# Cross attentions: statistics of eight tiles first, and the last keys and values computed in pieces between the first score pieces

### What does this kernel compute?

```python
x = x + mamba(layernorm(x))
x = x + cross(layernorm(x), ctx, ctx, mask, ...)    # L0_xattn, masked
x = x + bitffn(layernorm(x))
x = x + self_attention(layernorm(x))
x = x + cross(layernorm(x), ctx, ctx, ...)          # L1_xattn, no mask
x = x + attention_and_experts(layernorm(x))

def cross(query, key, value, mask, wq, bq, wk, bk, wv, bv, wo, bo):
    q, k, v = heads(query @ wq + bq), heads(key @ wk + bk), heads(value @ wv + bv)
    score = einsum('bhqd,bhkd->bhqk', q, k)
    score = where(mask, score, -inf)
    out = einsum('bhqk,bhkd->bhqd', softmax(score / sqrt(16)), v)
    return merge(out) @ wo + bo
```

### What does the change do?

VectorE takes the statistics of eight tiles and their coefficients first, then the statistics of the other 24, whose coefficients come after the first queries are taken. ScalarE normalizes the first batch item right after the first group of keys. TensorE computes the keys per half of the output and the values per group of two items; the last group of keys and the last four of values come between the first eight score pieces. The SyncE queue shifts queries between the shifts of keys. The product of the value bias with wo comes before the last of these score pieces. The work itself is the same, except that the coefficients are computed in two parts.

```diff
@@ -1044,6 +1044,7 @@
     NH2 = len(HALVES)
     QB = 4
     CHUNKS = B // 4
+    EARLY = 8
 
     with Stage(nc, kind) as st:
         sb, ps, sem = st.sb, st.ps, st.sem
@@ -1056,7 +1057,6 @@
             mask8, mask8T = sb("mask8", [P, NT, NK], U8), sb("mask8T", [NK, B, S], U8)
             maskb, maskTb = sb("maskb", [P, NT, NK], BF16), sb("maskTb", [NK, B, S], BF16)
         bias_k, bias_q = sb("bias_k", [P, 2, DC]), sb("bias_q", [P, DC])
-        pad = sb("pad", [P, 1])
         stats = sb("stats", [P, NT, 6])
         veps, guess, tmp, r1, shift = (sb(n, [P, NT]) for n in ("veps", "guess", "tmp", "r1", "shift"))
         kT = [sb(f"kT{a}", [P, DC, B * NK]) for a in range(2)]
@@ -1102,7 +1102,8 @@
             if masked:
                 sp.dma_start(whole(mask8), A["c0_mask"]).then_inc(mask_loaded, 16)
                 sp.dma_start(whole(mask8T), A["c0_maskT"]).then_inc(mask_loaded, 16)
-            for b in range(CHUNKS):
+            def shift_keys(b):
+
                 sp.wait_ge(kT_taken, (b + 1) * DC)
                 there = kT[1][:, :, b * KB:(b + 1) * KB]
                 sp.dma_start(there[0:112, :, :], kn[b % 2][16:P, :, :]).then_inc(k_moved[b], 16)
@@ -1127,7 +1128,9 @@
                             sp.dma_start(q[a][i % QB][16:P:32, c, t * P:(t + 1) * P], topT[e:P:32, :]).then_inc(top_moved, 16)
 
             for i in range(3):
+                shift_keys(i)
                 shift_queries(i)
+            shift_keys(3)
             move_tops(0)
             def write_out(i):
 
@@ -1184,17 +1187,16 @@
                     nc.scalar.activation(kn[b % 2][:, m, :], ps_t[:, m, 0:KB], ACT.Identity,
                                          bias=bias_k[:, 1, m:m + 1], scale=half[:, 1:2]).then_inc(kT_taken, 1)
 
-            def take_values(b):
-
-                for n in (2 * b, 2 * b + 1):
-                    act.wait_ge(v_ps, n + 1)
-                    nc.scalar.activation(V[:, 2 * n:2 * n + 2, :, 0:HD],
-                                         ps_t[0:NK, 2 + n % 2, :].rearrange("p (b h e) -> p b h e", b=2, h=NH),
-                                         ACT.Identity).then_inc(v_taken, 1)
+            def take_values(n):
+
+                act.wait_ge(v_ps, n + 1)
+                nc.scalar.activation(V[:, 2 * n:2 * n + 2, :, 0:HD],
+                                     ps_t[0:NK, 2 + n % 2, :].rearrange("p (b h e) -> p b h e", b=2, h=NH),
+                                     ACT.Identity).then_inc(v_taken, 1)
 
             def normalized(i):
 
-                act.wait_ge(coef_ready, 1)
+                act.wait_ge(coef_ready, 1 if i < EARLY // LT else 2)
                 after(act, turned, i - 1)
                 for t in range(LT):
                     n = i * LT + t
@@ -1238,21 +1240,26 @@
                                      ACT.Identity).then_inc(aoT_ready, 1)
 
             act.wait_ge(bias_ready, 1)
-            for b in range(2):
-                take_keys(b)
-                take_values(b)
+            take_keys(0)
             normalized(0)
+            take_values(0)
+            take_values(1)
+            take_xnT(0)
             normalized(1)
-            take_xnT(0)
-            take_keys(2)
+            take_keys(1)
             take_values(2)
+            take_values(3)
             take_xnT(1)
             normalized(2)
+            take_keys(2)
+            take_values(4)
+            take_xnT(2)
+            take_values(5)
+            normalized(3)
             take_keys(3)
-            take_values(3)
-            take_xnT(2)
-            normalized(3)
             take_top(0)
+            take_values(6)
+            take_values(7)
             for i in range(B + 1):
                 if i < B:
                     exps(i, 0)
@@ -1282,11 +1289,23 @@
                     ins = nc.vector.tensor_scalar(bias_k[:, a, c:c + 1], bk[:, c:c + 1], half[:, a:a + 1],
                                                   half[:, 2 + a:3 + a], ALU.mult, ALU.add)
             ins.then_inc(bias_ready, 1)
-            layer_norm_stats(nc, ch, X, NT, stats, mv, pad)
-            inverse_root(nc, ch.link, mv, NT, veps, guess, tmp, r1)
-            ch.link(nc.vector.scalar_tensor_tensor(out=shift[:, :], in0=mv[:, :, 0], scalar=-1.0, in1=r1[:, :],
-                                                   op0=ALU.mult, op1=ALU.mult))
-            nc.vector.memset(pad[:, :], 0.0).then_inc(coef_ready, 1)
+            def tile_stats(lo, hi):
+
+                for t in range(lo, hi):
+                    (ch.mark if t < hi - 1 else ch.link)(nc.vector.bn_stats(stats[:, t, :], X[:, t, :]))
+
+            def coefficients(lo, hi):
+
+                for t in range(lo, hi):
+                    (ch.mark if t < hi - 1 else ch.link)(nc.vector.bn_aggr(mv[:, t, :], stats[:, t, :]))
+                m, v, g, w, r = mv[:, lo:hi, :], veps[:, lo:hi], guess[:, lo:hi], tmp[:, lo:hi], r1[:, lo:hi]
+                inverse_root(nc, ch.link, m, hi - lo, v, g, w, r)
+                nc.vector.scalar_tensor_tensor(out=shift[:, lo:hi], in0=m[:, :, 0], scalar=-1.0, in1=r, op0=ALU.mult,
+                                               op1=ALU.mult).then_inc(coef_ready, 1)
+
+            tile_stats(0, EARLY)
+            coefficients(0, EARLY)
+            tile_stats(EARLY, NT)
             dve.wait_ge(loaded, NLOAD)
             ch.link(nc.vector.tensor_scalar(bias_q[:, :], bq[:, :], SCALE, None, ALU.mult))
             for c in range(DC):
@@ -1351,16 +1370,18 @@
 
             dve.wait_ge(zeroed, 1)
             take_q(0)
+            coefficients(EARLY, NT)
             take_q(1)
             tops(0, 0)
             tops(0, 1)
             take_q(2)
             tops(0, 2)
-            dve.wait_ge(bias_ps, 1)
-            nc.vector.tensor_tensor(bo[:, :], bo[:, :], ps_o[:, 0:D], ALU.add).then_inc(bo_ready, 1)
             tops(0, 3)
             for n in range(len(STEPS)):
                 tops(1, n)
+                if n == 2:
+                    dve.wait_ge(bias_ps, 1)
+                    nc.vector.tensor_tensor(bo[:, :], bo[:, :], ps_o[:, 0:D], ALU.add).then_inc(bo_ready, 1)
             for i in range(B + 1):
                 for n in range(len(STEPS)):
                     if i + 3 < B and n == 3:
@@ -1380,26 +1401,23 @@
 
         @block.tensor
         def _(pe):
-            def keys(b):
-
-                if b:
-                    pe.wait_ge(kT_taken, b * DC)
-                for m in range(DC):
+            def keys(b, m):
+
+                after(pe, kT_taken, (b - 1) * DC + m + 1)
+                for c in range(DC):
+                    mm = nc.tensor.matmul(ps_t[:, m, 0:KB], wk[:, c, m * P:(m + 1) * P], ctxT[:, c, b * KB:(b + 1) * KB],
+                                          start=(c == 0), stop=(c == DC - 1))
+                mm.then_inc(k_ps, 1)
+
+            def values(n):
+
+                after(pe, v_taken, n - 1)
+                for e in range(2):
                     for c in range(DC):
-                        mm = nc.tensor.matmul(ps_t[:, m, 0:KB], wk[:, c, m * P:(m + 1) * P], ctxT[:, c, b * KB:(b + 1) * KB],
+                        mm = nc.tensor.matmul(ps_t[0:NK, 2 + n % 2, e * D:(e + 1) * D],
+                                              ctxT[:, c, (2 * n + e) * NK:(2 * n + e + 1) * NK], wv[:, c, :],
                                               start=(c == 0), stop=(c == DC - 1))
-                    mm.then_inc(k_ps, 1)
-
-            def values(b):
-
-                after(pe, v_taken, 2 * b)
-                for n in (2 * b, 2 * b + 1):
-                    for e in range(2):
-                        for c in range(DC):
-                            mm = nc.tensor.matmul(ps_t[0:NK, 2 + n % 2, e * D:(e + 1) * D],
-                                                  ctxT[:, c, (2 * n + e) * NK:(2 * n + e + 1) * NK], wv[:, c, :],
-                                                  start=(c == 0), stop=(c == DC - 1))
-                    mm.then_inc(v_ps, 1)
+                mm.then_inc(v_ps, 1)
 
             def turn(i):
 
@@ -1553,34 +1571,44 @@
 
             pe.wait_ge(wk_loaded, 48)
             pe.wait_ge(ctx_loaded, 16)
-            keys(0)
+            keys(0, 0)
+            keys(0, 1)
             pe.wait_ge(loaded, NLOAD)
             values(0)
-            keys(1)
             values(1)
             turn(0)
-            keys(2)
+            keys(1, 0)
+            keys(1, 1)
             queries(0)
             values(2)
+            values(3)
             pe.wait_ge(q_ready, 1)
             turn(1)
-            keys(3)
+            keys(2, 0)
+            keys(2, 1)
             queries(1)
-            values(3)
             scores(0, 0)
+            values(4)
             pe.wait_ge(q_ready, 2)
             turn(2)
             scores(0, 1)
+            values(5)
             queries(2)
             scores(0, 2)
+            keys(3, 0)
+            scores(0, 3)
+            keys(3, 1)
+            turn_tops(0)
+            scores(1, 0)
+            values(6)
+            scores(1, 1)
```

(7 more changed lines are left out.)

### What does the profiler show before the change?

One profiled execution on the slowest core, in us unless ns is written; L12 is line 12 of the kernel. 1 busy time (PEld: TensorE's weight loads), 2 busy tenths in 40 slices (PEclk: granted clock), 3 DMA queues, 4 the chain that ended last, 5 costly groups with the idle time before them and its releaser, 6 DMA issues. The chain is left out here.

```text
span 3436.9 us, 60308 instructions
## 1 busy us (share of the span) xinstructions
PE 2871.8 (84%) x21562; PEld 2064.8 (60%) x21563; DVE 2347.2 (68%) x5371; ACT 1673.8 (49%) x3170; POOL 1140.5 (33%) x772
## 2 busy tenths in 40 slices
PE   5888888888868997477589999999978978987997
PEld 3666565656546665244355555555446657876887
DVE  5999999999982543799756666666334536653565
ACT  3666666666642443345324545555334535642332
POOL 2888888888840000000000000000000102234665
PEclk9989999999977998788779999999678989968999
DMA  3212111111210001000110111111021330044553
GB/s 127 99 50 93 55 80 68 68 80 56 92 60 26 16 16 42 10 1 1 34 22 12 21 21 21 21 21 21 1 68 29 58 53 17 1 154 173 192 192 127
DMA packets 59717, 197.32 MB, mean 57 GB/s; under 512 B 12607, under 2 KB 36927, under 8 KB 49511
## 3 DMA queue, kind: packets, MB, share of 16 engines
q1 hardware_dynamic: 54215, 179.91, 16.5%
q0 software_dynamic: 5280, 14.44, 1.2%
HBM read 153.46 MB, written 15.36 MB: 49 GB/s over the span
## 5 line engine op out<-in xcount | busy, mean ns | idle before, releaser
L360 POOL TENSOR_TENSOR mamba_u<-mamba_dtx,mamba_bc 128x1024 f32<-128x1024 f32 x256 | 598.7, 2362 | 144.1 <-PE mamba_ps_y L623 144.0
L446 ACT ACTIVATE mamba_ps_decay<-mamba_dt,mamba_a 128x256 f32<-128x256 f32 x1024 | 426.3, 463 | 218.5 <-DVE mamba_hc L533 152.5
L524 DVE TENSOR_TENSOR_SCAN mamba_ps_decay<-mamba_ps_decay,mamba_u 128x1024 f32<-128x1024 f32 x192 | 439.4, 2288 | 11.1 <-POOL mamba_u L360 11.1
L1792 ACT ACTIVATE self_prob<-self_ps_t 128x1024 f32<-128x1024 f32 x256 | 255.5, 1023 | 216.1 <-DVE self_ps_t L1901 173.1
L2019 PE MATMUL self_ps_s<-self_qk 16*128 16x256 f32 x1968 | 301.4, 426 | 54.5 <-DVE self_top L1890 47.8
L2045 PE MATMUL self_ps_t<-self_qk 20*128 20x256 f32 x2048 | 315.2, 436 | 0.8 <-ACT self_prob L1792 0.8
L1890 DVE CUSTOM_DVE_ANT_0 self_sums<-self_ps_s,self_bias 128x256 f32<-128x256 f32 x492 | 179.3, 421 | 157.0 <-PE self_ps_s L2019 142.9
L1730 POOL TENSOR_TENSOR self_ao<-self_part 128x512 f32<-128x512 f32 x16 | 20.4, 1274 | 798.3 <-DVE self_part L1918 798.3
L2019 PEld LDWEIGHTS self_ps_s<-self_qk 16*128 16x128 f32 x1968 | 180.1, 197 | 151.7 <-DVE self_top L1890 94.0
L1223 ACT ACTIVATE cross_prob<-cross_ps_t 120x1024 f32<-120x1024 f32 x128 | 130.9, 1024 | 267.7 <-PE cross_ps_t L1475 267.7
L1315 DVE TENSOR_REDUCE cross_top<-cross_ps_s 128x8 f32<-128x960 f32 x128 | 148.2, 1158 | 159.3 <-PE cross_ps_s L1443 159.3
(11 more groups left out here) (423 smaller groups left out, 6459.3 us busy)
## 6 DMA issues: line engine op xcount, KB each, us to landing
mamba_bc<-mamba_rows SPq DMA_DIRECT2D x32, 2048.0 KB, 9.4
dealt<-in_moe_w_dram SPq DMA_DIRECT2D x39, 1024.0 KB
self_qk<-self_stage SPq DMA_DIRECT2D x128, 96.0 KB, 3.8
cross_q<-cross_q SPq DMA_DIRECT2D x32, 224.0 KB, 2.8
experts_got<-rows SPq DMA_DIRECT2D x39, 128.5 KB, 2.3
X<-in_x_dram SPq DMA_DIRECT2D x4, 1024.0 KB, 8.6
cross_q<-cross_topT SPq DMA_DIRECT2D x256, 2.0 KB
scratch<-X SPq DMA_DIRECT2D x16, 256.0 KB, 6.7
```

The lines of the kernel that those rows point to most:

```text
L360: nc.gpsimd.tensor_tensor(u[:, g % NU, :, :], dtx[k][:, m:m + 1, :].broadcast_to([P, Q, N]), bc[k][:, Q * q:Q * (q + 1), :], ALU.mult).the ...
L446: ins = nc.scalar.activation(decay_of(g)[:, s, :], dt[k][:, m, :], ACT.Exp, scale=a[:, m, Q * q + s:Q * q + s + 1])
L524: nc.vector.tensor_tensor_scan(flat(h_of(g)), flat(decay_of(g)[:, :, :]), flat(u[:, g % NU, :, :]), 0.0, ALU.mult, ALU.add).then_inc(h_rea ...
L1792: nc.scalar.activation(prob[n % RING][:, 2 - 2 * e:4 - 2 * e, :, :].rearrange("p j a n -> p j (a n)"), ps_t[1 - e][:, :, :], ACT.Exp).then ...
```

### How long did it take before?

| | us |
|---|---|
| median of 3 runs | 3436.9 (3432.48 to 3440.86) |
| the profiled execution, its own time / its span | 3439.06 / 3436.9 |
| TensorE busy in the span | 2871.8 (84%) |
| VectorE, ScalarE, GpSimd busy | 2347.2, 1673.8, 1140.5 |
| first cross attention: first DMA issued / first keys / last score piece ahead of the loop ends | 1001.62 / 1010.69 / 1075.49 |
| second cross attention: the same | 2518.82 / 2528.53 / 2590.59 |
| a group of keys on TensorE (8 matmuls of 128x480) | 3.39 |
| two groups of values (16 matmuls of 120x256) | 3.62 |
| a group of keys on ScalarE (4 activations) | 0.75 each |
| the maximum of a score piece on VectorE, mean | 1.158 |

### What was predicted before the run?

TensorE's program order, with what it waits for, was taken as the bound; 7 us of idle time and 3 us of low clock per stage, 10 us twice, gave 3436.9 - 20 = 3417 us, between 3407 and 3429.

### What happened to the run time?

Run time went down by 1.1%.

The changed kernel takes 3395.43 us in the median (3384.03 to 3405.66), the kernel before 3434.69 us beside it: ratio 0.9894, with a 95% interval from 0.9857 to 0.9931. That is 39 us less, between 24 and 49 us by the interval. The profiled execution took 3404.22 us, its span is 3402.0 us.

What follows compares the result with a forecast made beforehand.

Steps and rivals of the forecast that it cites:

- keys and values that fill TensorE's waits for the maxima: Score pieces of each cross attention: 10.6 us of keys and values, in halves of 1.7 to 1.8, cover maxima of 1.16 us.
- the two reasons given for the gaps: TensorE's idle gaps: normalization waits for all 32 statistics; the first score piece waits for shifted queries, later pieces for maxima.
- About 7 us of idle time and 3 us of low clock in each stage: Start of each cross attention: 7 us of idle time and 3 us of low clock credited, 10 us twice.
- TensorE has some 53 us of work at full speed: From the first keys on: some 53 us of TensorE work, so the last score piece ends near 1065, not 1075.5.
- Normalization starts late because all 32 statistics come first: Tile normalization starts at 1026.28 after 32 statistics of 10.54 us and 32 aggregations; the change moves it to near 1017.
- The first score piece moves up because the shifts of the queries no longer stand behind all the key shifts: First score piece waits until 1046.49 for shifted queries queued behind four key shifts; it moves to about 1034.5.
- Slower, if the pieces wait for ScalarE to empty their buffers: Both cross attentions: 10.6 us per stage put in, only some 6 regained, clock staying low; 3446 us, chance of slower 0.03.
- The loop is unchanged and starts earlier; the moved tops don't hold it: Loop behind each start: unchanged, simply starts earlier; the moved tops land later relative to the scores but before they are wanted.

### Why was the prediction wrong?

The prediction was 3417 us, with a range from 3407 to 3429, as 10 us saved in each cross attention. The kernel takes 3395.43 us. The direction, the place and the main mechanism, keys and values that fill TensorE's waits for the maxima, were right. The size was not, nor was one of the two reasons given for the gaps.

**The main cause.** Each cross attention reaches its loop about 15 us earlier: the stretch from the first keys to the last score piece ahead of the loop is 49.6 us instead of 64.8 in the first and 46.9 instead of 62.1 in the second, 30.4 us in all. The change in one of them alone made the kernel 19.6 us and 19.3 us faster. What carries most of it are the keys and values that stand between the score pieces. With these put ahead of the pieces, and all else as in the change, the stretches are 63.9 and 57.1 us: 14.3 and 10.2 of the 15.2 us are gone, and the kernel takes 3415.32 us, against 3394.48 for the changed kernel beside it.

**"About 7 us of idle time and 3 us of low clock in each stage": the term that was mis-sized.** It was 8.6 us of idle time and 6.7 us of clock in the first, and 8.7 and 6.6 in the second. The idle part was cut down with no reason in the rows: 8.8 us stood there in the first and 8.9 in the second, where "about 10" was read, and 0.2 are left in either. The clock part was more than twice the 3 us, and its size could have been read: before, the last three pieces and their masks take 2.07 and 0.98 us instead of 1.15 and 0.58, the one ahead of them 1.73, and a group of queries 3.63 us instead of 1.89, which is 6.3 us together (3 x 1.32 + 0.58 + 1.74). The low clock is no property of the place: with matmuls of no use put into the waits of the kernel before, the pieces took 1.15 us at a granted clock of 1.00, though each needs the maximum before it as before. Before, TensorE had waited 1.26 us ahead of each such piece and run at 0.50.

The Trainium skill says in "TensorE: Matmul & The Clock Gate", section "What's actually happening", that "the default state is throttled, and activity releases the throttle", and its section "A second HAM failure mode: psum-queue depth-cycling" tells of a clock that goes up and down with short pauses between groups of matmuls. The traces here agree: from 1064 to 1075 us TensorE is busy 8.44 of 11 us at a granted clock of 0.50 in the kernel before, and 11 of 11 at 1.00 with the added matmuls.

**"TensorE has some 53 us of work at full speed": too much.** The 297 matmuls were busy for 49.3 us, start at the lower clock included. Durations of rows added up give the 53, and in the changed kernel's own stretch 53.3 us, but rows overlap: a score piece has rows of 0.57 and 1.15 us, 1.72 together, and the next matmul starts 1.58 us after its beginning (1031.13 to 1032.71). The 3 us of low clock follow from the 53, as 56.0 busy us before less 53; with 49.3 they would have been 6.7.

**"Normalization starts late because all 32 statistics come first": wrong.** In the kernel before the coefficients were ready at 1022.2 us and ScalarE, busy with keys and values, came to the first normalization at 1026.28 and waited for nothing:

```profile
1021.92 0.19 DVE L1287 SCALAR_TENSOR_TENSOR cross_shift<-mv_next,cross_r 128x32 f32<-128x32 f32 x1
```

The split statistics alone gave the same starts as before (77.0 and 73.4 us from the stage's first DMA to the loop's first transposed scores, before 77.0 and 73.1) and a ratio of 0.9991. They are worth something only behind the new orders: with those and all statistics first, ScalarE waited 4.07 us and TensorE 3.20 us, and the stretches were 3.3 and 2.3 us longer than in the first trace of the changed kernel, 1.8 and 1.6 us longer than in the second.

**"The first score piece moves up because the shifts of the queries no longer stand behind all the key shifts": right in time, small in worth.** It started 22.5 us after the first keys instead of 35.8; the prediction had 23.8 (1034.5 - 1010.69). Three groups of keys stand ahead of it, not two as the prediction says, and its 10.6 us for the rest are right for one group of keys and four of values. TensorE's own wait for the shifted queries had been 1.18 us. With the same early shifts and the keys and values ahead of the pieces only 0.9 us of the first stage was saved, and 5.0 of the second.

**"Slower, if the pieces wait for ScalarE to empty their buffers": not met.** In the changed kernel TensorE stands 0.2 us in the whole stretch, and that for a maximum.

**"The loop is unchanged and starts earlier; the moved tops don't hold it": right.** The loops took 286.2 us instead of 286.7, and 241.1 instead of 243.7.

**The range left out how far executions differ.** The two starts would make it 3436.9 - 30.4 = 3406.5 us, just below the range. The measured median is 11 us lower still. The self attention between the two cross attentions took 806 to 835 us in ten traces with the same instructions; the changed kernel itself showed 834.9 and 819.8, and a kernel whose code is that of before up to its end showed 807.5. So this part doesn't need the change. But the kernel before, and that with the statistics alone, took 825 to 829 us there in three traces, and the kernels with new orders, or with matmuls added, have medians 4 to 17 us lower than their starts and loops explain; whether the changed orders make the higher clock more frequent in the stages behind them, or these are chance, stays open. The interval of the change, 24 to 49 us, holds the 30.4 us.

### What carries over to other kernels?

Where an engine's order alternates with a wait of about a microsecond for another engine's reduction, put independent work of the same engine into the waits, even if it could all have been done earlier. Here 10.6 us of keys and values in such waits were worth 14.3 us in one stage and 10.2 in the other, since the matmuls beside the waits also came back to the full clock. When such a gain is estimated from a profile, take the idle time whole, add the slow rows' excess over the same rows at full speed, and take busy time of a stretch rather than a sum of rows. Before a late input is blamed, see whether its consumer was waiting for it at all.

### What was not expected of the hardware?

The clock can cost a kernel more than the idle time that lowers it. With the keys and values ahead of the score pieces the first cross attention had 5.6 us more idle time than in the changed kernel and 8.9 us more busy time for the same 297 matmuls; in the second it was 5.5 us and 4.8 us.

The clock differs between executions of the same instructions on a TensorE that is busy most of the time. In the last 106 to 135 us of the self attention it is busy for 84 to 90% of the time (89.88 of 107.51, 121.78 of 134.94) and is granted 0.87 in one execution and 0.62 in another; the first 700 us of that stage have 634 to 636 busy us and a clock of 0.93 or 0.94 in all ten traces. The length of this last part alone moves the time of the program by up to 29 us.

Keeping TensorE busy up to the loop had opposite effects on the two loops. In the kernels before and after, both loops of the first cross attention begin with a spell of low clock (their first transposed scores take 0.78 us a matmul and not 0.47) and take 286.7 and 286.2 us, as in all the other traces (285.7 to 286.9). With the added matmuls the spell is gone and the loop took 280.4 us. But the loop of the second cross attention took 249.4 us with them, against 241 to 245 us in the nine other traces, at a granted clock of 0.89 instead of 0.91. What decides between the two isn't shown.
